# Another order, other PSUM banks and fewer unused products in the feed-forward part of a two-layer block

## The diff under test

TensorE runs 16 unused products behind the output sum, not 24. The two halves of the turned rows go to two banks; ScalarE copies the high part of the first ahead of its third root, VectorE that of the second, and both low parts. The first piece is widened in step with the halves, up and gate side by side, and three pieces are widened before the first one is turned. Up and gate of the first three pieces and all four turned pieces have banks that nothing else in this part holds at the time. In narrow, the products with the high part come first and wait only for it. ScalarE and VectorE follow the same order.

```diff
--- before.py
+++ after.py
@@ -263,6 +263,9 @@
         work += [bank[:] for bank in proj]
         work.append(pair[:, 512:1024])
         attn = proj[WARM_BANK - PROJ_BANK][:, 0:D]
+        up_ps, gate_ps, turned_ps = ([work[b][:, 0:WIDE] for b in banks] for banks in (
+            (0, PAIR_BANK, 2, 0), (1, LAST_BANK, PROJ_BANK, 1), (WARM_BANK, PROJ_BANK + 2, PAIR_BANK, LAST_BANK)))
+        x2_ps = [work[b][:, 0:P] for b in (PROJ_BANK, PROJ_BANK + 2)]
         xp = pair[:].rearrange("p (r c) -> p r c", r=BLK)
 
         x_loaded, small_loaded = sem("x_loaded"), sem("small_loaded")
@@ -302,7 +305,7 @@
         asum_ready, scale_step, low_ready, digits_ready = (sem("asum_ready"), sem("scale_step"), sem("low_ready"),
                                                            sem("digits_ready"))
         fin_step, x2_ready, x2_filled, x2_hi_ready, x2_split = (
-            sem("fin_step"), sem("x2_ready"), sem("x2_filled"), sem("x2_hi_ready"), sem("x2_split"))
+            sem("fin_step"), sem("x2_ready"), sem("x2_filled"), [sem(f"x2_hi_ready{k}") for k in range(KT)], sem("x2_split"))
         up_filled, gate_filled, up_silu, hid_made, hid_turned, hid_hi_ready, hid_split, down_filled = (
             sem("up_filled"), sem("gate_filled"), sem("up_silu"), sem("hid_made"), sem("hid_turned"),
             sem("hid_hi_ready"), sem("hid_split"), sem("down_filled"))
@@ -827,51 +830,56 @@
 
             pe.wait_ge(x2_ready, 1)
             for k in range(KT):
-                ins = pe.transpose(proj[0][:, k * P:(k + 1) * P], xc[:, k * P:(k + 1) * P], ident[:])
-            ins.then_inc(x2_filled, 1)
+                pe.transpose(x2_ps[k], xc[:, k * P:(k + 1) * P], ident[:]).then_inc(x2_filled, 1)
             pe.wait_ge(digits_ready, 3)
 
             def widen(c):
 
-                for w, (ps, filled, free) in enumerate(((work[c % 2], up_filled, up_silu),
-                                                        (work[2 + c % 2], gate_filled, hid_made))):
-                    if c == 0 and w == 0:
-                        pe.wait_ge(x2_hi_ready, 1)
-                    if c >= 2:
-                        pe.wait_ge(free, c - 1)
+                for w, (ps, filled, free) in enumerate(((up_ps[c], up_filled, up_silu), (gate_ps[c], gate_filled, hid_made))):
+                    if c == 3:
+                        pe.wait_ge(free, 1)
                     for i, (part, k) in enumerate((part, k) for part in (x2_hi, x2_lo) for k in range(KT)):
-                        if c == 0 and w == 0 and part is x2_lo:
-                            pe.wait_ge(x2_split, 1)
                         at = k * E + WIDE * c
-                        ins = pe.matmul(ps[:, 0:WIDE], part[:, k, :], ffn_w[:, w, at:at + WIDE], start=(i == 0),
+                        ins = pe.matmul(ps, part[:, k, :], ffn_w[:, w, at:at + WIDE], start=(i == 0),
                                         stop=(i == 2 * KT - 1))
                     ins.then_inc(filled, 1)
 
+            def widen_first():
+
+                for i, (part, k) in enumerate((part, k) for part in (x2_hi, x2_lo) for k in range(KT)):
+                    if part is x2_hi:
+                        pe.wait_ge(x2_hi_ready[k], 1)
+                    else:
+                        pe.wait_ge(x2_split, k + 1)
+                    for w, (ps, filled) in enumerate(((up_ps[0], up_filled), (gate_ps[0], gate_filled))):
+                        ins = pe.matmul(ps, part[:, k, :], ffn_w[:, w, k * E:k * E + WIDE], start=(i == 0),
+                                        stop=(i == 2 * KT - 1))
+                        if i == 2 * KT - 1:
+                            ins.then_inc(filled, 1)
+
             def turn(c):
 
                 pe.wait_ge(hid_made, c + 1)
-                if c >= 2:
-                    pe.wait_ge(hid_split, c - 1)
                 for i in range(N_TURN):
-                    ins = pe.transpose(proj[1 + c % 2][:, i * P:(i + 1) * P], hid[:, N_TURN * c + i, :], ident[:])
+                    ins = pe.transpose(turned_ps[c][:, i * P:(i + 1) * P], hid[:, N_TURN * c + i, :], ident[:])
                 ins.then_inc(hid_turned, 1)
 
             def narrow(c):
 
-                pe.wait_ge(hid_split, c + 1)
-                for e in range(N_TURN * c, N_TURN * (c + 1)):
-                    for part in (hid_lo, hid_hi):
+                for part, split in ((hid_hi, hid_hi_ready), (hid_lo, hid_split)):
+                    pe.wait_ge(split, c + 1)
+                    for e in range(N_TURN * c, N_TURN * (c + 1)):
                         ins = pe.matmul(proj[0][:, 0:D], part[:, e, :], ffn_w[:, 2, e * D:(e + 1) * D],
-                                        start=(e == 0 and part is hid_lo), stop=(e == ET - 1 and part is hid_hi))
+                                        start=(e == 0 and part is hid_hi), stop=(e == ET - 1 and part is hid_lo))
                 if c == N_CHUNKS - 1:
                     ins.then_inc(down_filled, 1)
 
-            widen(0)
+            widen_first()
             widen(1)
+            widen(2)
             turn(0)
-            widen(2)
+            widen(3)
             turn(1)
-            widen(3)
             turn(2)
             narrow(0)
             turn(3)
@@ -1104,6 +1112,8 @@
                                    accum_out=asum[:, g:g + 1]).then_inc(asum_ready, 1)
 
             layer_root(1, 2)
+            act.wait_ge(x2_filled, 1)
+            act.activation(x2_hi[:, 0], x2_ps[0], ACT.Copy).then_inc(x2_hi_ready[0], 1)
             layer_root(1, 3)
             act.preload_act_table_set(SILU_SET)
             def up(c):
@@ -1112,22 +1122,22 @@
                     act.wait_ge(up_scaled, 1)
                 act.wait_ge(up_filled, c + 1)
                 act.activation(hid[:, N_TURN * c:N_TURN * (c + 1)],
-                               work[c % 2][:, 0:WIDE].rearrange("p (e f) -> p e f", e=N_TURN), ACT.Silu,
+                               up_ps[c].rearrange("p (e f) -> p e f", e=N_TURN), ACT.Silu,
                                scale=row[:, 0:1]).then_inc(up_silu, 1)
 
             def high(c):
 
                 act.wait_ge(hid_turned, c + 1)
                 act.activation(hid_hi[:, N_TURN * c:N_TURN * (c + 1)],
-                               proj[1 + c % 2][:, 0:WIDE].rearrange("p (e f) -> p e f", e=N_TURN),
+                               turned_ps[c].rearrange("p (e f) -> p e f", e=N_TURN),
                                ACT.Copy).then_inc(hid_hi_ready, 1)
 
             up(0)
             up(1)
+            up(2)
             high(0)
-            up(2)
+            up(3)
             high(1)
-            up(3)
             high(2)
             high(3)
             act.preload_act_table_set(EXP_SET)
@@ -1386,11 +1396,11 @@
                                      op1=ALU.add).then_inc(x2_ready, 1)
             dve.wait_ge(x2_ready, 1)
             moments(lambda a: xc[:], 1, fin_step, 3)
-            dve.wait_ge(x2_filled, 1)
-            dve.tensor_copy(x2_hi[:], proj[0][:, 0:D].rearrange("p (k t) -> p k t", k=KT)).then_inc(x2_hi_ready, 1)
-            dve.wait_ge(x2_hi_ready, 1)
-            dve.tensor_tensor(x2_lo[:], proj[0][:, 0:D].rearrange("p (k t) -> p k t", k=KT), x2_hi[:].bitcast(F32),
-                              ALU.subtract).then_inc(x2_split, 1)
+            dve.wait_ge(x2_filled, 2)
+            dve.tensor_copy(x2_hi[:, 1], x2_ps[1]).then_inc(x2_hi_ready[1], 1)
+            for k in range(KT):
+                dve.wait_ge(x2_hi_ready[k], 1)
+                dve.tensor_tensor(x2_lo[:, k], x2_ps[k], x2_hi[:, k].bitcast(F32), ALU.subtract).then_inc(x2_split, 1)
             dve.wait_ge(rstd_ready, 3)
             dve.wait_ge(scale_step, 4)
             dve.tensor_tensor(row[:, 0:1], scale[:, 0:1], rstd[:, 1:2], ALU.mult).then_inc(up_scaled, 1)
@@ -1405,22 +1415,22 @@
                 at = slice(N_TURN * c, N_TURN * (c + 1))
                 dve.wait_ge(gate_filled, c + 1)
                 dve.wait_ge(up_silu, c + 1)
-                dve.tensor_tensor(hid[:, at], work[2 + c % 2][:, 0:WIDE].rearrange("p (e f) -> p e f", e=N_TURN),
+                dve.tensor_tensor(hid[:, at], gate_ps[c].rearrange("p (e f) -> p e f", e=N_TURN),
                                   hid[:, at], ALU.mult).then_inc(hid_made, 1)
 
             def low(c):
 
                 at = slice(N_TURN * c, N_TURN * (c + 1))
                 dve.wait_ge(hid_hi_ready, c + 1)
-                dve.tensor_tensor(hid_lo[:, at], proj[1 + c % 2][:, 0:WIDE].rearrange("p (e f) -> p e f", e=N_TURN),
+                dve.tensor_tensor(hid_lo[:, at], turned_ps[c].rearrange("p (e f) -> p e f", e=N_TURN),
                                   hid_hi[:, at].bitcast(F32), ALU.subtract).then_inc(hid_split, 1)
 
             gate(0)
             gate(1)
+            gate(2)
             low(0)
-            gate(2)
+            gate(3)
             low(1)
-            gate(3)
             low(2)
             low(3)
 
@@ -1441,7 +1451,7 @@
 N_INV = sum(2 * len(parts_of(j)) for j in range(BLK - 1))
```

(2 more changed lines are left out.)

## The computation

```python
def ternary_quant(w):
    scale = jnp.mean(jnp.abs(w)) + EPS
    q = jnp.clip(jnp.round(w / scale), -1.0, 1.0) * scale
    return w + jax.lax.stop_gradient(q - w)
...
wu, wg, wd = ternary_quant(W_up), ternary_quant(W_gate), ternary_quant(W_down)
up = jnp.einsum('bsd,ed->bse', x, wu)       # x: 4 x 256 x 256, weights 1024 x 256
gate = jnp.einsum('bsd,ed->bse', x, wg)
hidden = jax.nn.silu(up) * gate
return jnp.einsum('bse,de->bsd', hidden, wd)
...
x = x + _layernorm(attention(_layernorm(x)))
x = x + _layernorm(ffn(_layernorm(x)))
```

## The kernel as it stood

| | |
|---|---|
| time, median of 3 runs | 152.27 us (151.99 to 154.26) |
| time of the profiled execution | 152.33 us |
| span of its slowest core (core 1) | 150.6 us |
| spans of the 8 cores | 149.0 to 150.6 us |
| granted clock of core 1, mean | 0.974 |
| granted clock of core 1, 135 to 147 us | 1.00 |
| TensorE busy, 135 to 138 / 138 to 141 / 141 to 144 / 144 to 147 us | 3.00 / 2.39 / 3.00 / 2.50 us |
| VectorE busy, the same stretches | 2.23 / 1.73 / 1.93 / 1.63 us |
| ScalarE busy, the same stretches | 0.50 / 2.26 / 2.20 / 2.05 us |

### Its profile

How to read it: one execution, slowest core, us unless ns; L and a number is a source line. 1 busy time by engine, 2 the same in 40 slices (tenths; PEclk the granted TensorE clock), 3 DMA queues, 4 the chain that set the end, 5 groups by cost and what they waited for, 6 DMA issues and landing times.

```text
span 150.6 us, 3341 instructions; the slowest of 8 cores (149.0 to 150.6 us)
## 1 busy us (share of the span) xinstructions
PE 135.1 (90%) x1092; PEld 118.7 (79%) x1092; DVE 121.7 (81%) x364; ACT 115.0 (76%) x346; POOL 73.4 (49%) x124
## 2 busy tenths in 40 slices
PE   7899999798999999999559978799999999998990
PEld 7778786597998888843259978599999999887970
DVE  0537998899699999999999799996478795787653
ACT  3134799999986569999999999999869755514671
POOL 7742999459988999999950840900030000000000
PEclk9999999999999999999986999959999999999998
DMA  5880660743004754440009960000044000000000
GB/s 117 261 273 14 205 220 9 274 139 101 38 4 139 192 202 156 139 152 3 0 13 305 250 276 0 4 0 0 2 144 141 0 4 0 0 0 0 4 0 35
DMA packets 3888, 14.38 MB, mean 95 GB/s; under 512 B 416, under 2 KB 928, under 8 KB 3488
## 3 DMA queue, kind: packets, MB, share of 16 engines
q1 hardware_dynamic: 3872, 14.17, 30.0%
HBM read 14.04 MB, written 0.13 MB: 94 GB/s over the span
## 4 chain that ended last, share of the span: by engine, by line
PE 50%; ACT 33%; DVE 9%; issue 4%; DMA 3%; ACTq 0%; DVEq 0%
PE work L633 10%; PE pair L633 8%; PE proj L599 8%; DVE chan_k L358 5%; PE proj L817 5%; ACT chan_v L899 4%; PE proj L633 4%; PE work L651 3%; DMA x_sb<-in_x 3%; ACT L1038 3%; PE work L846 2%; ACT chan_k L899 2%; ACT raw_v L911 2%; PE work L712 2%; ACT L1040 2%
## 5 line engine op out<-in xcount | busy, mean ns | idle before, releaser
L599 PE MATMUL proj<-yo,w_raw 128*128 128x256 f32 (+1 forms) x192 | 37.8, 348 | 1.5 <-DVE chan_k L358 1.4
L599 PEld LDWEIGHTS proj<-yo,w_raw 128*128 128x128 f32 x192 | 31.4, 190 | 6.1 <-DVE chan_k L358 2.4
L358 DVE SCALAR_TENSOR_TENSOR chan_v<-raw_v,small,chan_v 128x255 f32<-128x255 f32 (+2 forms) x48 | 23.0, 550 | 0.1
L358 DVE SCALAR_TENSOR_TENSOR chan_k<-proj,small,chan_k 128x255 f32<-128x255 f32 (+2 forms) x48 | 19.0, 471 | 1.2 <-ACT chan_k L899 1.1
L453 POOL TENSOR_TENSOR chan_q<-chan_q,shifted 128x256 f32<-128x256 f32 x24 | 17.6, 734 | 1.9
L476 POOL TENSOR_TENSOR chan_q<-chan_q,eg 128x512 f32<-128x512 f32 x4 | 5.9, 1474 | 24.8 <-PE pair L651 13.5
L448 POOL TENSOR_TENSOR shifted<-raw_q,small 128x256 f32<-128x256 f32 x24 | 14.9, 623 | 0.0
L1162 DVE TENSOR_TENSOR pair<-prod,pair 128x110 f32<-128x110 f32 (+30 forms) x56 | 12.2, 259 | 0.2
L1157 DVE TENSOR_TENSOR prod<-lb,pair 128x110 f32<-128x110 f32 (+30 forms) x56 | 11.9, 248 | 0.3
L899 ACT ACTIVATE chan_k<-proj,small 128x256 f32<-128x256 f32 x16 | 6.6, 474 | 3.6 <-PE proj L599 3.6
L599 PE MATMUL proj<-w_raw,yo 128*128 128x512 f32 x16 | 7.6, 605 | 1.3 <-ACT zs L1049 1.1
(11 more groups left out here) (282 smaller groups left out, 381.6 us busy)
## 6 DMA issues: line engine op xcount, KB each, us to landing
w_raw<-in_w_pieces SPq DMA_DIRECT2D x16, 512.0 KB, 3.9
ffn_raw<-in_w_ffn SPq DMA_DIRECT2D x3, 1024.0 KB, 10.5
w_o<-in_w_out SPq DMA_DIRECT2D x4, 512.0 KB, 4.8
x_sb<-in_x SPq DMA_DIRECT2D x1, 256.0 KB, 3.9
small<-in_small SPq DMA_DIRECT2D x1, 144.5 KB, 3.8
out<-x_sb SPq DMA_DIRECT2D x1, 128.0 KB, 1.7
```

What stands on the lines that cost most here:

```text
L358: engine.scalar_tensor_tensor(out=acc, in0=src, scalar=w_conv[:, s, h, TAPS - 1 - back:TAPS - back], in1=acc, op0=ALU.mult, op1=ALU.add).t ...
L599: ins = pe.matmul(ps, a, b, start=(i == 0), stop=(i == len(terms) - 1))
```

## Forecast, written ahead of the run

The prediction took TensorE's work to bound the end, with the last product 1.0 to 1.3 us earlier and the norm and store unchanged. From 152.27 us it took 1.15 us, giving 151.1 us, range 150.5 to 151.9 us.

## Measured

Faster: a run takes 1.0% less time than it did.

The changed kernel takes 150.73 us (median of 4 runs, 150.14 to 150.93), the kernel before 152.13 us beside it (151.86 to 154.26). The ratio is 0.9896, with a 95% interval of 0.9873 to 0.9919: 1.6 us less, 1.2 to 1.9 us. The forecast was 151.1 us, 150.5 to 151.9 us. The 154.26 us of the kernel before lies over 1.5% above its fastest time; the ratio is formed without such executions, and the difference of the two medians, 1.40 us, lies within its interval. The profiled execution took 150.70 us; its slowest core, core 4, has a span of 149.0 us.

The account below looks back on a forecast made before the run.

Parts of the forecast that it names:

- the base of the forecast: At the end of the program TensorE is nearly always the engine the end waits for, at the full granted clock.
- the end of the last product: In the feed-forward stage, the last product ends near 145.2 to 145.5 us, 1.0 to 1.3 us earlier.
- With 16 fillers (unused products) in place of 24 the transposes start 0.85 us earlier: Ahead of the transposes, 16 unused products end near 137.3 us; the transposes start near 137.5 us, 0.85 us earlier.
- The table load limits what the early start can give, unless there is other work: First silu can't start before about 140.0 us; TensorE runs three pieces of wide products first, so doesn't need it early.
- The load would start 0.1 us later because of ScalarE's copy: Ahead of the first silu, the 1.28 us table load from 138.59 us moves some 0.1 us later.
- 0.4 us of stalls in the first piece and 6.5 us of work: 48 products and 8 turns make about 6.5 us; 0.4 us of stalls at the start, each low half following its subtraction.
- The silus and copies of ScalarE end near 144.3 us, just in time: ScalarE's chain of four silus and four copies runs from 140.0 us and ends near 144.3 us, just in time.
- High parts first helps at the last piece, and lets products start before a low part exists: Last piece waits for its low part with two products to go, not four; products start before a low part exists.
- The clock could fall with fewer fillers: In the tail, the granted clock falls, products take twice as long, time about 155.5 us; slower by over 2%: chance 0.04.

## Review

### Why the prediction was right

From the start of xc, the instruction that makes the rows ready for turning, to the start of the output store the kernel takes 10.09 us where it took 11.63 us. The main cause of these 1.54 us (1.6 us of the time, 1.2 to 1.9 us) is that TensorE's work in the feed-forward part starts 1.01 us earlier behind xc and then runs with shorter breaks, 6.81 us for what took 7.33 us. That TensorE is what the end waits for there was the base of the forecast, and it held: with the old first split put back the table load stayed where it was, TensorE's first product came 0.29 us later, and the end 0.46 us later. The time lay in the forecast range, but the end of the last product did not: it came 1.53 us earlier behind the ready rows, where 1.0 to 1.3 us had been forecast.

- **With 16 fillers (unused products) in place of 24 the transposes start 0.85 us earlier: right, 0.82 us.** 24 of them ended at 138.36 us, 1.03 us behind the ready rows (137.33 us), and the transposes started 0.87 us behind the rows. With 16 they start 0.05 us behind them. With the 24 put back and all else changed the stretch from xc to the store grew by 0.77 us, from 10.09 to 10.86 us.
- **The table load limits what the early start can give, unless there is other work: right, and the core of it.** The load starts 1.75 us behind xc and takes 1.28 us, and silu starts 3.04 us behind xc, whether the first wide product comes at 1.33 us or at 1.62 us. With 16 fillers alone, in the old order, the stretch shrank by only 0.30 us: TensorE had made two pieces and waited for the first to come back. With the old order put back into the changed kernel the stretch grew by 1.01 us. In both kernels piece 0 is turned 4.10 us behind xc. Neither half gives the gain alone: 0.30 us for the fillers, 0.77 us for the rest, 1.54 us for both. The Trainium skill, page "ScalarE: Activation LUTs", section "What ACT_TABLE_LOAD costs", has 1283 ns for the load and adds about 1380 ns of drain; the trace agrees on the load (1.28 us) and shows no such drain behind it: silu starts at 139.82 us, 0.01 us behind the end of the load. The measured 1.28 us is what counts here.
- **The load would start 0.1 us later because of ScalarE's copy: wrong, without effect.** The copy ended at 137.97 us and the root behind it started at 137.98 us; its input was ready only at 137.94 us, so the copy cost the root next to nothing, and the load stayed at 1.75 us behind xc.
- **0.4 us of stalls in the first piece and 6.5 us of work: somewhat too much.** The first wide product started 1.33 us behind xc, where the forecast had 1.46 us (138.3 less 136.84), and from there to the end of the last one it took 6.81 us, not 6.9 us. That is 0.31 us of stalls. The forecast's own terms (138.3 + 6.5 + 0.4) end at 145.2 us, 1.31 us earlier than before; it took 1.15 us, the middle of 1.0 to 1.3 us, with no term for the difference. So of the 0.39 us between 1.15 us and the measured 1.54 us, 0.13 us is the start, 0.09 us the stalls and the rest this margin. With the old split put back, the stretch grew by 0.46 us: 0.29 us until the first product and 0.17 us in the first eight.
- **The silus and copies of ScalarE end near 144.3 us, just in time: too late.** The last copy ended 7.09 us behind xc, where the forecast had 7.46 us, and TensorE did not wait for it.
- **High parts first helps at the last piece, and lets products start before a low part exists: the first is wrong, the second right.** With the old order of high and low parts in the last products the stretch grew by 0.25 us (one run), and all of it was ahead of piece 1, whose low part is late. At the last piece nothing was waited for in either order.
- **The clock could fall with fewer fillers: a real risk that 16 of them avoid.** The granted clock stayed at 1.00, 2.4 GHz, throughout the stage with 16. With none it fell to 0.50, 1.2 GHz, for some 3.4 us, close behind 2 us without TensorE work, and the median was 152.10 us. The forecast's price for that, 155.5 us, was far too high, as the clock came back after 3.4 of the 8.4 us of the stage; it does not follow from the forecast's own terms either, as 6.5 us of work at half the pace would give about 157.6 us. The Trainium skill, page "TensorE: Matmul & The Clock Gate", section "Part 1: The HAM clock gate", has an idle state of the clock at 1.2 GHz and a busy one at 2.4 GHz; the rows at 0.50 and 1.00 agree.

The separate PSUM banks were not tried by themselves, and what they give alone is not shown. With the old order put back, the new banks, first split and order of high and low parts were together worth 0.23 us over the kernel that has only fewer fillers (11.10 against 11.33 us). In the new order two banks for up and two for gate would hold up the third piece: its products start at 140.05 us, while silu has read the first piece only at 140.29 us. That is an estimate of 0.2 to 0.3 us for the banks, from rows of the changed kernel (VectorE is through with the gate products of the first piece at 140.82 us). The Trainium skill, page "Perfetto Trace Analysis", section "Matmuls", advises that independent groups of products rotate through different PSUM banks, so that one is read out while the next runs; this case is such a one, but no run here separates banks from order.

### What to carry to other kernels

Before an engine is started earlier, look for the next fixed point that another engine sets (here the end of a table load, 1.75 + 1.28 us behind the start of xc) and count the work in hand up to it: here two pieces were too few and three enough, and only with the third did the earlier start pay in full. Of the three numbers of fillers tried, the one that ended as the real work became ready was the best: eight more, which held the transposes back by 0.82 us, cost 0.77 us, and none at all cost 1.3 to 1.6 us, nearly all through the clock. Numbers between none and 16 were not tried. To compare parts of a program whose cores drift apart by 1.5 us ahead of them, take the stretch between two of its own instructions; here it agreed within 0.05 us on the eight cores in every kernel whose granted clock stayed at 1.00 while TensorE worked there.

### What the runs showed of the hardware

- Without the fillers the granted clock fell from 1.00 to 0.50 on all eight cores, close behind 1.99 us without TensorE work (core 1: 135.05 to 137.04 us), in a program that had kept TensorE busy before. Where it fell differed from core to core: 0.8 us behind the start of xc on core 6, in the transposes, 1.35 us on core 1, as the wide products began, and 2.5 us on core 3, 1.1 us into them. So a gap can be paid for in the work behind it. On core 1 the clock stayed at 0.50 for some 3.4 us of work. The stretch grew by 1.6 us on cores 1 and 3 and by 1.3 us on core 6, where the low clock began ahead of the wide products.
- A break in a run of pipelined products costs more than the idle time printed: 0.65 us of idle before one transpose was 0.82 us from start to start.
